# Cross-attention on one core: probabilities times V in two blocks of four key tiles instead of one tile at a time

**Profiler page.** The page is one execution under the profiler, slowest core; times in us unless marked ns, Lnnn a source line. Parts: engine busy times, 40 slices in busy tenths (PEclk is TensorE's granted clock), DMA queues, the critical chain, the costliest instruction groups (busy, mean ns, idle before and its releaser), DMA issues.

```text
span 569.7 us, 7811 instructions
## 1 busy us (share of the span) xinstructions
PE 533.6 (94%) x2320; PEld 306.5 (54%) x2320; DVE 377.8 (66%) x512; ACT 324.9 (57%) x576; POOL 324.6 (57%) x288
## 2 busy tenths in 40 slices
PE   4688999999999999999999999999999999999991
PEld 4555555555565655556565555556555555655331
DVE  5476577667667776766667766666776676677267
ACT  4638665757466474737557473755747474665430
POOL 2306856466556754476565655576564765556740
PEclk9899999999999999999999999999999999999997
DMA  8000000001000010001000010000000000000002
GB/s 274 21 1 1 12 26 0 1 1 37 1 1 0 0 37 0 0 0 37 0 0 0 0 37 0 0 0 21 16 0 0 0 28 0 0 2 0 1 0 74
DMA packets 12381, 8.95 MB, mean 16 GB/s; under 512 B 720, under 2 KB 12368, under 8 KB 12368
## 3 DMA queue, kind: packets, MB, share of 16 engines
q1 hardware_dynamic: 12368, 8.78, 5.0%
HBM read 7.73 MB, written 1.05 MB: 15 GB/s over the span
## 4 chain that ended last, share of the span: by engine, by line
PE 80%; DVE 8%; ACT 7%; issue 2%; DMA 2%; SPq 1%; DVEq 0%; ACTq 0%
PE heads L419 22%; PE aux L315 20%; PE sweep L370 11%; PE st L404 10%; PE st L406 9%; DVE piece_max L710 4%; PE aux L450 4%; PE row L433 3%; ACT o_hi L606 2%; ACT probs L598 2%; DMA probs<-in_ctx 2%; ACT qb L585 1%; PE row L390 1%; DVE o_lo L736 1%; DVE o_norm L723 1%
## 5 line engine op out<-in xcount | busy, mean ns | idle before, releaser
L280 POOL TENSOR_TENSOR ksum<-ksum,probs 128x512 f32<-128x512 f32 x192 | 246.3, 1283 | 152.1 <-ACT probs L598 144.9
L598 ACT ACTIVATE probs<-st 128x512 f32<-128x512 f32 x256 | 149.7, 598 | 149.7 <-PE st L406 146.7
L710 DVE TENSOR_REDUCE piece_max<-sweep 128x1 f32<-128x512 f32 x256 | 172.7, 688 | 80.8 <-PE sweep L370 80.1
L419 PE MATMUL heads<-probs,v 128*64 128x512 f32 x512 | 136.7, 616 | 0.0
L370 PE MATMUL sweep<-ka,qa 128*128 128x512 f32 x256 | 112.7, 450 | 8.0 <-DVE piece_max L710 7.0
L404 PE MATMUL st<-qa,ka 128*128 128x512 f32 x256 | 106.7, 417 | 2.4 <-ACT probs L598 1.5
L406 PE MATMUL st<-qb,kb 65*128 65x512 f32 x256 | 101.2, 395 | 0.0
L370 PEld LDWEIGHTS sweep<-ka,qa 128*128 128x128 f32 x256 | 48.2, 188 | 81.3 <-DVE piece_max L710 71.6
L280 POOL TENSOR_TENSOR ksum<-probs 128x512 f32<-128x512 f32 x32 | 41.0, 1281 | 59.6 <-ACT probs L598 59.6
L404 PEld LDWEIGHTS st<-qa,ka 128*128 128x128 f32 x256 | 48.3, 189 | 38.5 <-issue 23.2
L695 DVE SCALAR_TENSOR_TENSOR qb<-aux,qa 64x512 fp32r<-64x512 f32 x32 | 22.0, 687 | 64.3 <-ACT qa L555 64.3
(11 more groups left out here) (69 smaller groups left out, 521.6 us busy)
## 6 DMA issues: line engine op xcount, KB each, us to landing
probs<-in_ctx SPq DMA_DIRECT2D x4, 512.0 KB, 8.0
w_raw<-in_L_xattn_W_qs SPq DMA_DIRECT2D x8, 128.0 KB, 2.1
w_raw<-in_L_xattn_W_ks SPq DMA_DIRECT2D x8, 128.0 KB, 2.3
w_raw<-in_L_xattn_W_vs SPq DMA_DIRECT2D x8, 128.0 KB, 2.3
y<-in_x SPq DMA_DIRECT2D x2, 512.0 KB, 5.1
wo_raw<-in_L_xattn_fc_w SPq DMA_DIRECT2D x8, 128.0 KB, 2.0
out<-y SPq DMA_DIRECT2D x4, 256.0 KB, 2.2
probs<-in_L_xattn_fc_b SPq DMA_DIRECT2D x1, 128.0 KB, 6.4
```

The lines of the kernel that those rows point to most:

```text
L280: eng.tensor_tensor(ksum[ph.batch][:, head, :], left, probs[ph.batch][:, head, kt, :], ALU.add).then_inc(ksum_done, 1)
L419: last = nc.tensor.matmul(heads[half, :], v[other][:, kt, half], probs[other][:, head, kt, :], start=(kt == 0), stop=(kt == KT - 1))
L598: nc.scalar.activation(probs[me][:, head, kt, :], st[c % 2][:, :], ACT.Exp).then_inc(exp_done, 1)
L710: nc.vector.tensor_reduce(piece_max[:, head, half, qt:qt + 1], sweep[half][:, :], AX.X, ALU.max, negate=True).then_inc(piece_done, 1)
```

**Old kernel.**

| | before |
|---|---|
| time of an execution, median | 572.59 us |
| span of the profiled execution | 569.7 us |
| TensorE matmuls busy | 533.6 us (94%) |
| VectorE busy | 377.8 us (66%) |
| ScalarE busy | 324.9 us (57%) |
| GpSimd busy | 324.6 us (57%) |
| granted TensorE clock, 68 to 101 us | 1.00 |
| chain that ended last, TensorE's share | 80% |
| reductions of the sweeps (line 710), 256 of them | mean 688 ns |
| steady phase, first score to first score (294.56 to 327.4 us) | 32.8 us |
| TensorE waiting for line 710, 101 to 461 us | 3.8 us in 11 waits |

**Computes.**

```python
# x: (2, 512, 256), ctx: (2, 1024, 256), 16 heads of 64
qh = (x @ W_qs).reshape(B, 512, 16, 64)
kh = (ctx @ W_ks).reshape(B, 1024, 16, 64)
vh = (ctx @ W_vs).reshape(B, 1024, 16, 64)
attn = softmax(einsum('bqhd,bkhd->bhqk', qh, kh) / 8, axis=-1)
out = einsum('bhqk,bkhd->bqhd', attn, vh).reshape(B, 512, 1024)
x = out @ fc_w + fc_b + x
return layernorm(x) * ln_g + ln_b        # over the last axis, eps 1e-5
```

**Modification.** TensorE's order inside a phase is changed; no instruction is added or taken away. Key tiles 0 to 3 of times_v stand together behind scores(2), directly followed by the denominators, in every phase. Key tiles 4 to 7 stand together behind scores(8) and sweep_piece(5). project_v(0) stands ahead of scores(5) instead of behind it, and scores(6) behind sweep_piece(1) instead of ahead of sweep_piece(0). The orders of the other engines are as they were.

```diff
                 scores(0)
                 scores(1)
-                times_v(0)
                 project_q()
                 project_k(0)
                 scores(2)
-                if ph.attend:
-                    denominators()
+                for kt in range(KT // 2):
+                    times_v(kt)
+                denominators()
                 scores(3)
-                times_v(1)
                 project_k(1)
                 scores(4)
-                times_v(2)
+                project_v(0)
                 scores(5)
-                project_v(0)
-                scores(6)
                 sweep_piece(0)
                 sweep_piece(1)
-                times_v(3)
-                if not ph.attend:
-                    denominators()
+                scores(6)
                 sweep_piece(2)
                 scores(7)
                 max_row(1)
...
                 project_v(1)
                 sweep_piece(4)
                 scores(8)
-                times_v(4)
                 sweep_piece(5)
+                for kt in range(KT // 2, KT):
+                    times_v(kt)
                 scores(9)
                 sweep_piece(6)
-                times_v(5)
                 sweep_piece(7)
                 scores(10)
                 sweep_piece(8)
-                times_v(6)
                 sweep_piece(9)
                 scores(11)
                 sweep_piece(10)
-                times_v(7)
                 sweep_piece(11)
                 scores(12)
                 max_row(0)
```

**After the run.** New time over old: 1.0937, so slower.

The changed kernel takes 625.78 us (median of 4 executions, 624.81 to 627.89) against 572.41 us before: the ratio is 1.0937, 95% interval 1.0912 to 1.0961. It is 53.4 us slower. The profiled execution spans 623.1 us (569.7 before). First, lines of its page: busy time of the engines, and the chain that ended last.

The account below looks back on a forecast made before the run. TensorE at full granted clock was taken to bound the kernel. Saved edges and added waits summed to about plus 2.2 us in each of 14 phases, 31 us, and some 1 us in the last attending phase: 604 us, 589 to 613.

Parts of the forecast that it names:

- The edges saved: TensorE, each phase: nine lone stretches become two, seven edges of 0.34 us fall away, minus 2.4 us a phase.
- The wait at project_v(0): Denominators end at about 304.0 instead of 301.1, so project_v(0) starts at about 308.9 with TensorE dry at 306.3: plus 2.6 us.
- What that wait does to the clock: TensorE in a steady phase: taken to run at full granted clock; no term for a fall of the clock.
- The pile of reductions behind the second block: VectorE before the last sweep: about 7 us against 5.5 of TensorE work, plus 1.6 to 1.9, less 0.3 waited before.
- The wait at project_q for the output's addition: project_q directly follows the second score but must wait for the addition ending at 296.08: plus 0.7 us a phase.
- What a lone tile covers: Waits forecast at project_q, plus 0.7 us, and project_v(0), plus 2.6; no term for the first sweep.
- the one us of the last attending phase: Last attending phase: scores lose their filler against the exponentials, some 1 us more.

**Why the prediction was right about the direction and wrong about the size.**

The main cause of the slowdown is the place of the denominators. Standing behind the first block of four key tiles they end 8.9 us into the phase instead of 6.5; VectorE's reciprocal of 3.36 us and two low parts of k (what rounding k left) follow, and TensorE stands idle for 2.4 us in front of project_v(0), the projection that needs them done, in each phase. With the denominators moved ahead of the block and nothing else changed, the kernel took 595.0 us instead of 625.8: 30.8 of the 53.4 us came back, those of the low clock behind that wait among them.

Point by point:

- **The edges saved: right.** The prediction took 1.2 us for a lone tile, 0.9 for one in a block, and so 2.4 us a phase for seven edges of 0.34. In the changed trace the stretch of four tiles and denominators pushes the next score from where it would stand (324.39 + 0.23) to 329.16, and the instruction behind that by 0.11 more: 4.65 us for five pieces that cost 6.0 alone. The second block costs 3.8 for four that cost 4.8. Together that is 2.35 us.
- **The wait at project_v(0): right in mechanism and size.** Forecast was a start 14.3 us into the phase and 2.6 us of loss; it starts 13.9 to 14.6 us into it, up to 2.85 us after the matmul ahead instead of 0.23. The change also put project_v(0) ahead of one score, whose 0.46 us of matmuls could have stood in the wait; no run put it back, so up to 0.46 of the 2.6 us may be that, by estimate, and not the denominators.
- **What that wait does to the clock: left out. This is the step that failed.** The prediction put the wait at "plus 2.6", took TensorE at full clock throughout, and so gave the clock nothing in its sum. In 10 of 13 phases the granted clock falls from 1.00 to 0.5 at the end of that wait or up to 1.5 us behind it, for some 3.4 us. With ten surplus matmuls in the wait the clock stayed at 1.00 and the kernel took 612.0 us, 13.8 us less. Waits of the same length (2.44 us) stood with and without a fall behind them, so its length alone does not tell which phase has one.
- **The pile of reductions behind the second block: mechanism right, size short.** Forecast were 1.3 to 1.6 us net. The block leaves VectorE short of work, and its reductions of the sweeps, the query-times-key products behind the block, then keep TensorE waiting. From the first sweep behind the block to project_out it takes 9.3 us in one kind of phase and 8.5 in the other; before it was 10.66 with three lone tiles in it, so 7.06 without. That is 2.2 and 1.4. The 0.8 between them is VectorE's low part of the heads, which takes 1.50 us instead of 0.69 where GpSimd is adding. The kernel before with the second block alone took 582.3 us, 10.7 more.
- **Waits of a quarter of a microsecond: left out.** The third sweep comes 0.25 us late, waiting for the reduction two before it.
- **The wait at project_q for the output's addition: right in mechanism, smaller on average.** Forecast 0.7; the changed trace shows 0.7 us from start to start beyond the usual in six of the 13 phases, and 0.1 to 0.2 in the others.
- **What a lone tile covers: left out at one place.** The prediction saw it for project_q and for project_v(0) but not for the first sweep, which needs the low parts of the second half of k. In the changed kernel that is hidden behind the longer wait; with that taken away it came out as an idle 0.74 us. With denominators first and tiles 4 to 7 apart the kernel took 584.8 us; with tiles 0 and 3 put back alone in front of project_q and project_v(0), 567.2.

The sum at full clock was forecast as 2.2 us a phase and measured, with the clock held up by surplus matmuls, as 35.66 - 32.84 = 2.8. Fourteen phases and the one us of the last attending phase make 40.5, and 612.0 - 571.6 is 40.4. That time lies within the forecast range of 589 to 613; the 13.8 us of the clock are what carried the result out of it. Part of the closeness is luck: project_q was put too high, the second block too low, and the small waits at nothing.

The parts do not add up one by one, since waits hide each other. Taken off in this order they are: low clock 1.08 us a phase, late denominators 1.62, second block 0.46, cover taken from project_q and the first sweep 1.11. What then is left is 0.37 us under the kernel before.

**What to carry to other kernels.**

Before putting small pieces of work together, list for each what it stood in front of: here a lone piece that cost 0.34 us at its edges covered 0.7 to 0.9 us of another engine's answer. A piece with a long chain behind it (here four matmuls, then 3.36 us of reciprocal, then a projection) goes ahead of a block, not behind it. And price a wait of TensorE twice, once for itself and once for the low clock that may follow; here that was 2.6 us and, in 10 of 13 phases, about 1.5 more. Filling the wait with surplus matmuls tells the two apart in one run.

**What the runs showed of the hardware.**

**The clock falls behind short waits.** Idle stretches of TensorE of 2.4 us were followed by the low level of the clock (0.5, 1.2 GHz) in 10 of 13 phases, in a kernel that is otherwise busy almost all the time; waits of 1.14 us at the last sweeps were not. How long the wait is does not settle it: in the kernel with tiles 0 and 3 alone again, in the last attending phase, the low level came 0.9 us behind the end of a wait of only 0.86 us, and phases with 2.44 us had none. The Trainium skill, "TensorE: Matmul & The Clock Gate", Part 1, says that a hardware monitor passes only half of the pulses when the engine has lately been idle; by that rule the fall belongs to the wait, and the run with the wait filled agrees, with no fall in any attending phase.

**VectorE is held while GpSimd adds.** The low part of the heads reads two tensors of SBUF, the memory on the chip. In the changed kernel's phases of even number it starts while GpSimd is in three additions in a row:

```profile
276.35 4.01 POOL L280 TENSOR_TENSOR ksum<-ksum,probs 128x512 f32<-128x512 f32 x3
279.41 1.50 DVE L729 TENSOR_TENSOR o_lo<-o_norm,o_hi 128x512 fp32r<-128x512 f32 x1 [0.47 <-ACT o_hi L599]
...
534.89 1.28 POOL L280 TENSOR_TENSOR ksum<-ksum,probs 128x512 f32<-128x512 f32 x1 [0.30 <-ACT probs L591]
536.04 0.69 DVE L729 TENSOR_TENSOR o_lo<-o_norm,o_hi 128x512 fp32r<-128x512 f32 x1 [0.48 <-ACT o_hi L599]
...
595.28 5.83 POOL L280 TENSOR_TENSOR ksum<-ksum,probs 128x512 f32<-128x512 f32 x4
596.24 0.87 DVE L729 TENSOR_TENSOR o_lo<-o_norm,o_hi 128x512 fp32r<-128x512 f32 x1 [3.03 <-ACT o_hi L599]
```

It ends 0.55 us after GpSimd's additions do (280.36), and takes 0.69 us at 536.04, where the addition that is running ends 0.13 us later. The traces have two cases between these. At 596.24 the addition has 0.33 us left, and the low part takes 0.87; in the last attending phase of the kernel before it has 0.80 left, and the low part takes 1.35. In each of the three long cases the low part ends 0.55 us behind the end of the addition during which it began. All four kernels with the second block in them have the 1.5 us in their steady phases of even number, and none of the four with tiles 4 to 7 alone has it. The Trainium skill, "SBUF — State Buffer", section "SBUF: two separate sides", says that a VectorE instruction with two SBUF inputs and a GpSimd instruction that reads SBUF shut each other out for a whole instruction. The traces agree but for 0.14 us: 0.94 us of the addition are left as the low part starts, so a full shut-out would make 0.94 + 0.69 = 1.63 us, and it takes 1.50. No run here moved the additions alone, so the cause is read from four distances and not tested.

**Half-width matmuls among full-width ones.** Each change from one kind to the other and back costs 0.34 us beyond the work itself (1.20 us for a lone tile, 0.87 inside a block); a run of sixteen pays it once. These matmuls are at the same time in plain float32 among rounded ones, and no run here tells which of the two makes the edge. Most of it shows as TensorE's weight loads that do not start ahead: the load of the first score behind a lone tile starts with the matmul itself, at 272.93 in the kernel before, and that of the matmul after it 0.2 us ahead.
